# Constants in three groups, score banks evicted by one engine each, and a last stage with eight banks

### What does this kernel compute?

```python
# x: (16, 512, 128) float32; 16 heads of width 8; 32 experts, 4 per token, capacity 1280
def _attn_block(x, ...):
    out = _layernorm(x, g1, b1);  x = x + (out @ (sf_w * mask).T + sf_b)
    out = _layernorm(x, g2, b2)
    scores = einsum('bhqd,bhkd->bhqk', q, k) / sqrt(D)
    att = relu(scores) * causal
    att = att / (sum(att, axis=-1, keepdims=True) + 1e-09)
    x = x + (einsum('bhqk,bhkd->bhqd', att, v) ... @ wo.T + bo)
    out = relu(_layernorm(x, g3, b3) @ ff1_w.T + ff1_b)
    return x + (out @ ff2_w.T + ff2_b)

def _moe(x, wg, w1, w2, w3, sw1, sw2, sw3):
    w, idx = _gate(xf, wg)              # group-limited top 4 of 32
    ...                                  # rows go to slots of their experts
    out = einsum('ech,ehd->ecd', silu(xe @ w1) * (xe @ w3), w2) * buf_w
    y = zeros(...).at[buf_tok].add(out)
    z = silu(xf @ sw1) * (xf @ sw3) @ sw2
    return y + z

x = _layernorm(x + _attn_block(x, ...))
x = _layernorm(x + _moe(x, ...))
```

### What does the change do?

There are three parts. (1) The constants are split into `first`, `qkv` and `rest`, each with its semaphore, and each engine waits for a group where it first reads it. The memsets of the stacks move from GpSimd to VectorE, others move to later slots, and the stack transfers are issued part by part, query and key in turn. (2) Each slot now holds score blocks of one kind: diagonal blocks alone (evicted by VectorE alone, two instructions) or others alone (evicted by ScalarE alone). The attention matrices are laid out by head. The context matmuls start two slots later. (3) In the last stage VectorE adds the four rows fully, TensorE does two identity matmuls in place of three, eight banks rotate in place of four, and the reciprocal root on GpSimd follows three batches behind.

```diff
-PE_AT = {... "pv": (3, 5, 6, 5), ...}
+PE_AT = {... "pv": (5, 6, 7, 7), ...}
-POOL_AT = {"xsf": -23, ...}
+POOL_AT = {"xsf": -21, ...}
...
-        CONST_IN = 16 * len(consts)
+        FIRST_IN, QKV_IN = 16 * len(first_sp + first_act), 16 * len(qkv_sp + qkv_act)
+        REST_IN = 16 * len(rest_sp)
...
-                    for stack, parts, order, ready in (
-                            (QS, QP, PARTS_Q, (q01_ready, q2_ready, q3_ready)),
-                            (KS, KP, PARTS_K, (k01_ready, k2_ready, k3_ready))):
-                        for part in range(3):
+                    for part in range(3):
+                        for stack, parts, order, ready in (
+                                (QS, QP, PARTS_Q, (q01_ready, q2_ready, q3_ready)),
+                                (KS, KP, PARTS_K, (k01_ready, k2_ready, k3_ready))):
...
-            nc.gpsimd.memset(KS[0][:, :, :], 0.0).then_inc(setup_pool, 1)
-            pool.wait_ge(const_in, CONST_IN)
...
-                    if isinstance(b.n, int) and b.n == -1 and s in (4, 14):
-
-                        nc.gpsimd.memset((QS, KS)[s == 14][1][:, :, :], 0.0).then_inc(second_zeroed, 1)
...
+            nc.vector.memset(QS[0][:, :, :], 0.0).then_inc(stacks_zeroed, 1)
+            nc.vector.memset(KS[0][:, :, :], 0.0).then_inc(stacks_zeroed, 1)
...
+                if (n, s) == (-1, 9):
+                    nc.vector.memset(QS[1][:, :, :], 0.0).then_inc(stacks_zeroed, 1)
+                    nc.vector.memset(KS[1][:, :, :], 0.0).then_inc(stacks_zeroed, 1)
...
             def mask_group(b, s):
 
                 hg, j = divmod(s, 5)
+                if j not in DIAGONAL:
+                    return
...
-                nc.vector.scalar_tensor_tensor(out=dst, in0=src, scalar=0.0, in1=mask, op0=ALU.max, op1=ALU.mult
-                                               ).then_inc(relu_dve, 1)
+                for side in range(SIDES):
+                    last = nc.vector.scalar_tensor_tensor(
+                        out=att_diagonal(hg, side, h),
+                        in0=SC[:, 2 * (s % 2) + side, :].rearrange("p (k q) -> p k q", k=TILES),
+                        scalar=0.0, in1=CAUSAL[:, 0:P].unsqueeze(1).to_broadcast([P, TILES, P]),
+                        op0=ALU.max, op1=ALU.mult)
+                last.then_inc(relu_dve, 1)
...
             def relu_group(b, s):
 
                 hg, j = divmod(s, 5)
-                act.wait_ge(relu_dve, SLOTS * b.n + s + 1)
-                if j == 0:
+                if j in DIAGONAL:
+                    return
+                act.wait_ge(sc_ready, SLOTS * b.n + s + 1)
...
+                if j in DIAGONAL:
+                    for key in range(TILES):
+                        for side in range(SIDES):
+                            last = block(DIAGONAL.index(j), side, key * P, key, key, 1)
+                elif j in WIDE:
+                    for key in range(2):
+                        for side in range(SIDES):
+                            last = block(WIDE.index(j), side, 2 * P * key, key, 2, 2)
                 else:
-                    for pair_at in range(2):
-                        block(4 * hg + 2 * pair_at, bank, 2 * P * pair_at, 2)
-                        last = block(4 * hg + 2 * pair_at + 1, bank + 1, 2 * P * pair_at, 2)
+                    for h in range(2):
+                        for key in (0, 2):
+                            for side in range(SIDES):
+                                last = block(h, side, 2 * P * h + P * (key // 2), key, key + 1, 1)
...
-        SUM_BANK = [SC[:, i, :] for i in range(4)]
+        SUM_BANK = [*T_BANK, *H1_BANK, *H3_BANK, *OUT_BANK]
...
-                if b > 0:
-                    rstd(b - 1)
-            rstd(NB - 1)
+                if b >= 3:
+                    rstd(b - 3)
...
+                a = b - 1
+                if 0 <= a < NB:
+                    y = Y4[a % YDEEP]
+                    dve.wait_ge(high_ready, a + 1)
+                    dve.wait_ge(low_ready, a + 1)
+                    nc.vector.tensor_tensor(y[:, :, 0, :], y[:, :, 0, :], y[:, :, 2, :], ALU.add
+                                            ).then_inc(four_ready, 1)
...
-                pe.wait_ge(high_ready, b + 1)
-                nc.tensor.matmul(SUM_BANK[b % DEEP], IDENT[:, :], ZX[:, b, :, :], start=True, stop=False)
-                nc.tensor.matmul(SUM_BANK[b % DEEP], IDENT[:, :], y[:, :, 0, :], start=False, stop=False)
-                pe.wait_ge(low_ready, b + 1)
-                nc.tensor.matmul(SUM_BANK[b % DEEP], IDENT[:, :], y[:, :, 2, :], start=False, stop=True
+                nc.tensor.matmul(SUM_BANK[b % SUMS], IDENT[:, :], ZX[:, b, :, :], start=True, stop=False)
+                pe.wait_ge(four_ready, b + 1)
+                nc.tensor.matmul(SUM_BANK[b % SUMS], IDENT[:, :], y[:, :, 0, :], start=False, stop=True
                                  ).then_inc(total_done, 1)
```

More of the change, by code:

```diff
@@ L202, in build @@
         LC = ctx.enter_context(nc.psum_tensor("LC", [P, 512], FP32))
-        const_in, filled = sem("const_in"), [sem(f"filled{i}") for i in range(3)]
+        first_in, qkv_in, rest_in, filled = sem("first_in"), sem("qkv_in"), sem("rest_in"), [sem(f"filled{i}") for i in range(3)]
         x_in = [sem("x_in0"), sem("x_in1")]
@@ L228, in build, with att_head, att_diagonal, att_wide @@
         sc_ready, relu_act, relu_dve = sem("sc_ready"), sem("relu_act"), sem("relu_dve")
+        def att_head(hg, side, h):
+            return ATT[hg % 2][:, SIDES * side + h, :]
+        def att_diagonal(hg, side, h):
+            return att_head(hg, side, h).rearrange("p (k q) -> p k q", k=TILES)[:, :, 0:P]
+        def att_wide(hg, h):
+            return ATT[hg % 2][:, h::2, 2 * P:8 * P].rearrange("p s (k q) -> p s k q", k=2)[:, :, :, 0:2 * P]
+        def att_rest(hg):
+            return ATT[hg % 2][:, :, :].rearrange("p s (k q) -> p (s k) q", k=2)[:, :, P:2 * P]
         pv_done, o_saved, ot_done, ctx_ready = sem("pv_done"), sem("o_saved"), sem("ot_done"), sem("ctx_ready")
@@ L239, in build, with by_side @@
             "rws_ready", "row_ready", "idx_ready"))
[L241 to L249, removed]
-        CONST_IN = 16 * len(consts)
-        SETUP_POOL, SETUP_DVE = 16, 12
+        def by_side(dst, src):
+            return [(dst[SIDES * 32 * i:SIDES * 32 * (i + 1), :],
+                     src.rearrange("(d h i) o -> i d h o", d=DH, i=SIDES)[i]) for i in range(SIDES)]
+        first_sp = [(SFT[:, :], sfT), (G1[:, :], g1)]
+        first_act = [(MASKT[:, :], maskT), (B1[:, :], b1), (SFB[:, :], sf_b.partition_broadcast(P))]
+        qkv_sp = [(H1[:, 0, 0:D], wqT), (G2[:, :], g2), *by_side(BQ, bq), (WV[:, :], wvT)]
+        qkv_act = [(H1[:, 1, 0:D], wkT), (B2[:, :], b2), *by_side(BK, bk), (BV[:, :], bv.partition_broadcast(P))]
+        rest_sp = [(BO[:, :], bo.partition_broadcast(P)), (FF2B[:, :], ff2_b.partition_broadcast(P)), (WO[:, :], woT),
+                   (FF1[:, :], ff1T), (G3[:, :], g3), (FF2[:, :, :], ff2T.rearrange("(c f) d -> f c d", f=P)),
+                   (B3[:, :], b3), (FF1B[:, :], ff1_b), (WG[:, :], wgT), (SW1[:, :], sw1), (SW2[:, :], sw2),
+                   (SW3[:, :], sw3)]
+        FIRST_IN, QKV_IN = 16 * len(first_sp + first_act), 16 * len(qkv_sp + qkv_act)
+        REST_IN = 16 * len(rest_sp)
+        SETUP_POOL, SETUP_DVE = 15, 7
         BANDS = ((0, TILES), (TILES, 2 * TILES), (2 * TILES, CT))
@@ L260, in _ @@
             sp.dma_start(X[0][:, :, :], x_v[0]).then_inc(x_in[0], 16)
-            for dst, src in consts[0::2]:
-                sp.dma_start(dst, src, allow_slow_non_contiguous=True).then_inc(const_in, 16)
+            for dst, src in first_sp:
+                sp.dma_start(dst, src, allow_slow_non_contiguous=True).then_inc(first_in, 16)
+            for dst, src in qkv_sp:
+                sp.dma_start(dst, src, allow_slow_non_contiguous=True).then_inc(qkv_in, 16)
+            for dst, src in rest_sp:
+                sp.dma_start(dst, src, allow_slow_non_contiguous=True).then_inc(rest_in, 16)
             def iteration(b):
@@ new lines, in _, with set_up @@
+            nc.vector.memset(KS[0][:, :, :], 0.0).then_inc(stacks_zeroed, 1)
+            def set_up(n, s):
+                if (n, s) == (-2, 18):
+                    dve.wait_ge(first_in, FIRST_IN)
+                    nc.vector.tensor_tensor(SFW[:, :], SFT[:, :], MASKT[:, :], ALU.mult).then_inc(sfw_ready, 1)
+                if (n, s) == (-1, 1):
+                    dve.wait_ge(qkv_in, QKV_IN)
+                    for i, weight in enumerate((WQ, WK)):
+                        nc.vector.tensor_copy(weight[:, :].rearrange("p (i d h) -> p i d h", i=SIDES, d=DH),
+                                              H1[:, i, 0:D].rearrange("p (d h i) -> p i d h", d=DH, i=SIDES)
+                                              ).then_inc(qk_weights, 1)
+                if (n, s) == (-1, 9):
+                    nc.vector.memset(QS[1][:, :, :], 0.0).then_inc(stacks_zeroed, 1)
```

(80 more changed lines are left out.)

115 lines of the change are left out of this document (60 added, 55 removed).

### Where does the old version spend its time?

How to read it: one execution, slowest core, us unless ns; L and a number is a source line. 1 busy time by engine, 2 the same in 40 slices (tenths; PEclk the granted TensorE clock), 3 DMA queues, 4 the chain that set the end, 5 groups by cost and what they waited for, 6 DMA issues and landing times. The chain is left out here.

```text
span 1371.6 us, 21519 instructions
## 1 busy us (share of the span) xinstructions
PE 1001.2 (73%) x6736; PEld 564.0 (41%) x6736; DVE 764.1 (56%) x2789; ACT 530.7 (39%) x931; POOL 898.3 (65%) x1014
## 2 busy tenths in 40 slices
PE   1578877978887888888888540599787787882175
PEld 0224434434443443344344320477665665661021
DVE  4346786677777777777777540254443443331075
ACT  0356654554455455545545210233222222220033
POOL 4423455776777677667666667377777777777565
PEclk9999999999999999999999765799899899897598
DMA  2576776542544254334333111766446445331493
GB/s 56 140 197 182 186 203 163 164 118 85 141 114 122 85 143 111 111 101 113 112 102 112 55 61 53 202 187 193 122 129 180 118 139 168 111 92 36 143 379 117
DMA packets 232221, 183.30 MB, mean 134 GB/s; under 512 B 20934, under 2 KB 211528, under 8 KB 232112
## 3 DMA queue, kind: packets, MB, share of 16 engines
q1 hardware_dynamic: 123232, 96.29, 24.4%
q10 hardware_dynamic: 86352, 48.08, 12.9%
q0 software_dynamic: 22528, 37.56, 8.9%
HBM read 63.43 MB, written 97.81 MB: 118 GB/s over the span
## 5 line engine op out<-in xcount | busy, mean ns | idle before, releaser
L1080 POOL DMA_INDIRECT y<-OUTB,IDS x320 | 311.0, 972 | 116.6 <-issue 95.3
L719 ACT ACTIVATE ATT<-SC 128x512 f32<-128x512 f32 (+1 forms) x320 | 218.3, 684 | 302.0 <-DVE ATT L495 295.6
L349 POOL DMA_INDIRECT slots<-ROWS,IDX x256 | 257.6, 1006 | 68.6 <-issue 68.4
L495 DVE SCALAR_TENSOR_TENSOR ATT<-SC,CAUSAL 128x512 f32<-128x512 f32 (+1 forms) x320 | 184.1, 576 | 103.0 <-PE SC L861 102.4
L898 PE MATMUL O<-ATT,VONE 128*9 128x512 f32 (+3 forms) x2048 | 186.2, 460 | 0.3 <-ACT OSB L724 0.3
L861 PE MATMUL SC<-QS,KS 64*128 64x512 bf16 (+3 forms) x1024 | 130.5, 316 | 18.4 <-DMA KS<-KP 14.5
L1118 ACT ACTIVATE SH<-SC 128x256 f32<-128x256 f32 (+1 forms) x128 | 62.8, 490 | 205.2 <-PE LA L1229 152.3
L1237 PE MATMUL LC<-W,HT 128*128 128x128 f32 x384 | 63.7, 310 | 56.5 <-DVE HT L1171 56.5
L331 POOL TENSOR_TENSOR VE<-MV,EPS 128x4 f32<-128x4 f32 x64 | 13.3, 207 | 125.1 <-DVE MV L465 124.6
L861 PEld LDWEIGHTS SC<-QS,KS 64*128 64x128 bf16 x1024 | 34.6, 95 | 141.6 <-ACT ATT L719 64.4
L1237 PEld LDWEIGHTS LC<-W,HT 128*128 128x128 f32 x384 | 59.3, 218 | 79.0 <-DVE HT L1171 70.0
(11 more groups left out here) (173 smaller groups left out, 2023.4 us busy)
## 6 DMA issues: line engine op xcount, KB each, us to landing
LIST<-slots SPq DMA_DIRECT2D x32, 805.0 KB
slots<-FILL ACTq DMA_DIRECT2D x64, 322.0 KB, 4.4
y<-FILL ACTq DMA_DIRECT2D x32, 512.0 KB
Y<-y SPq DMA_DIRECT2D x16, 1024.0 KB, 9.6
QS<-QP SPq DMA_DIRECT2D x96, 128.0 KB
KS<-KP SPq DMA_DIRECT2D x96, 128.0 KB
W<-in_w_dram SPq DMA_DIRECT2D x96, 64.0 KB
slots<-FILL ACTq DMA_DIRECT2D x32, 161.0 KB
```

Source lines behind the costliest of these rows:

```text
L349: pool.indirect_dma_start(out=slots[:, :], out_offset=bass.IndirectOffsetOnAxis(ap=IDX[f.par][:, tile, k:k + 1], axis=0), in_=ROWS[f.par][ ...
L495: nc.vector.scalar_tensor_tensor(out=dst, in0=src, scalar=0.0, in1=mask, op0=ALU.max, op1=ALU.mult).then_inc(relu_dve, 1)
L719: nc.scalar.activation(dst, src, ACT.Relu).then_inc(relu_act, 1)
L1080: pool.indirect_dma_start(out=y4[:, :], out_offset=bass.IndirectOffsetOnAxis(ap=IDS[q][:, tile:tile + 1], axis=0), in_=OUTB[q][:, tile, :] ...
```

### What were the times without the change?

| | us |
|---|---|
| median of 3 runs | 1379.32 (1371.39 to 1386.19) |
| the profiled execution | 1373.54, span 1371.6 |
| busy: TensorE matmul, VectorE, ScalarE, GpSimd | 1001.2, 764.1, 530.7, 898.3 |
| mean granted TensorE clock | 0.89 of full speed |

### Faster or slower?

Change in run time: -3.2%.

The kernel after took 1335.7 us in the median of 4 runs (1331.74 to 1339.08), the kernel before 1380.98 us; the ratio is 0.968, 95% interval 0.962 to 0.974. The profiled executions took 1373.54 us (span 1371.6) and 1331.74 us (span 1330.0).

A forecast was written before the change was run, and what follows sets the result against it. The prediction took TensorE, the busiest engine, to bound the loop, with fixed costs at the start and the end. Its terms were 1379 - 15 (start) - 8 (last stage) - 4 (loop) = 1352 us, range 1322 to 1378.

The forecast's parts named there:

- the three stretches: Whole kernel: fixed costs at the start and the end, and one steady loop with a double-edged effect; all three net savings.
- forecast minus 15: Start: 12 us from beginning statistics near 5 us, with the first group apart, and 3 us from earlier key parts.
- The step that every engine waits for the last constant: Start: every engine waits until 12.9 us for the last constant; a separate first group lets statistics begin near 5 us.
- the term of 3 us for the transfers in the order of parts: Start: first scores follow the last key transfer, at 50.96 us; earlier key parts save 3 us.
- the 1.1 of the forecast: Start: first normalisation takes 3.98 us beside a GpSimd memset; its four instructions take 1.11 us later on.
- forecast minus 8: Last stage: each batch falls from 4.20 to 3.7 us, 16 x 0.5 = minus 8 us.
- a circle of TensorE, VectorE and GpSimd: Last stage: TensorE, VectorE's statistics and three GpSimd operations form a circle that turns every 4.20 us.
- eight banks break it: Last stage: eight banks break the circle, leaving VectorE's 3.8 us, or 2.7 without the collision; 3.7 per batch taken.
- The forecast of a turn of 3.7 us: Last stage: VectorE's two additions, statistics and a shift of 1.22 us beside GpSimd's addition give 3.8; 3.7 taken.
- forecast minus 4: Loop, 50 to 830 us: ScalarE's wait for VectorE's mask goes, against 1024 score matmuls becoming 2048; minus 4 us net.
- the rival: Loop: 1024 more loads and starts, 40 to 50 ns each, add 45 us; time near 1400 us; slower by over 1%: 0.10.
- little of ScalarE's idle time sets the end: Loop: ScalarE idled 302 us before its relu, but TensorE only 18.4 us before scores, 14.5 of it for a transfer.

### Why was the prediction right, and where it was not?

The forecast was 1352 us in a range of 1322 to 1378, faster; 1335.7 us was measured, 45 us under the kernel before where 27 were forecast. The direction and the three stretches were right, two of the three terms were too small, and the cause given for the last stage was wrong.

The main cause of the outcome: three stretches became shorter by 13.3, 14.0 and 12.7 us, and no single one sets it. (a) The start no longer waits for the last constant. (b) In the loop each pair of score banks has one evicting engine, which takes VectorE out of 12 of 20 slots; this part of the change alone brought 9 us by the medians. (c) In the last stage the reciprocal root follows three batches behind and the shift four; that alone took the stage from 80.7 to 71.5 us.

**Start, forecast minus 15: 13.3 measured.** The step that every engine waits for the last constant was right: the first statistics began at 5.11 us in place of 14.45, 9.3 of the 13.3 us. The first score matmul moved from 51.0 to 37.7 us. In the profiled execution of the kernel before the engines were let go at 12.9 us, when the last constant had landed. In the traces of three other kernels with the same start, the engines were let go at 16.2 to 17.2 us and the first score matmul stood at 54.2 to 55.3 us, while the four traces with the new start have it at 37.7 to 38.7. Against those, the new start is worth 16 to 18 us, so its share of the 45 us between the medians is probably larger than the 13.3 of the two traces. The parts of the new start, the groups of constants and the moved memsets, were not run apart. Within it, the term of 3 us for the transfers in the order of parts was too large: with that order undone the first score moved by 0.9 us. The normalisation came down to 1.95 us, not to the 1.1 of the forecast, as GpSimd's addition to `X` (1.27 us) starts 0.17 us before it; the memset that ran beside it before (3.52 us, from 17.07 us) is gone.

**Last stage, forecast minus 8: 12.7 measured, by another mechanism.** The forecast saw a circle of TensorE, VectorE and GpSimd, and held that eight banks break it. This step failed, and that the stage became faster all the same was luck: the lag of the root was in the change too, and the forecast gave it no share. With four banks in place of eight, and all else of the change, the turn stayed at 3.26 us and the stage at 68.2 us. The circle was of two engines: VectorE's aggregation (0.38 us), GpSimd's `FVE` (0.56) and root (1.02), VectorE's shift (1.22, beside GpSimd's addition), its statistics (0.88), aggregation again. The sum is 4.06 us of a turn of 4.20, and TensorE is not in it. It could have been read before: VectorE waited 1.19 us in each turn for the root (its `FSHIFT` row), and GpSimd 1.31 us in each turn for the aggregation, which is one batch deep. Setting the root three batches and the shift four behind, with four banks and three identity matmuls, gave 9.2 of the 12.7 us. The other 3.3 us (71.5 to 68.2, with four banks in both), less than two executions can differ by, are put down to the addition that moved from TensorE to VectorE, the main other difference in this stage; with the lag alone the turns were uneven, 2.6 to 4.1 us, and GpSimd waited up to 1 us for the load of `Y`. This was not run apart.

The forecast of a turn of 3.7 us was a sum of VectorE's operations with a colliding shift of 1.22 us. After, the shift takes 0.15 us; it is the first addition that meets GpSimd's and takes 1.46 us in place of 0.66. VectorE's sum is 1.46 + 0.68 + 0.15 + 0.88 + 0.38 = 3.55 us, and yet a turn takes 3.27, because recorded times overlap at their edges. GpSimd's 3.25 us fill the turn as well. The page "SBUF — State Buffer" of the Trainium skill, section "SBUF: two separate sides", describes a port pair that VectorE, in an operation with two inputs from SBUF, and GpSimd hold in turn for a whole instruction. The trace agrees: VectorE's addition begins 0.35 us after GpSimd's of 1.26 us and ends 0.55 us after it.

**Loop, forecast minus 4: 14.0 us in the trace.** Three steps lie in it. That the doubled score matmuls could cost up to 45 us was the rival: 2048 score matmuls in the kernel before, with all else as it was, gave a ratio of 0.997 and a loop of 713.5 us against 712.4. One block of 512 columns in each half of the rows took 0.39 us uncut and 0.41 us as eight matmuls with eight loads. In the kernel after the mean of one matmul is 241 ns in place of 316, that of a load 97 in place of 95, and TensorE is busy with them for 129.6 us in place of 130.5, so the doubled loads are hidden. The page "TensorE: Matmul & The Clock Gate" of the Trainium skill, section "The mechanism", says that a weight load overlaps a running matmul when their row groups differ. The rows here show that the loads are hidden, and not beside the matmuls of which rows.

That little of ScalarE's idle time sets the end, because TensorE idled only 18.4 us before scores, was true of that wait (18.5 us after), but the step took it for the whole of TensorE's part. In the last eight sequences, 18.9 us shorter, TensorE idled 9.7 us less in all and was busy 9.2 us less, at a granted clock of 0.96 in place of 0.93. The forecast had a term for neither.

How VectorE comes into it is shown in part. When VectorE was made to wait for scores again in every slot, with nothing else changed, the median rose by 8.5 us and the loop by 12.9; when ScalarE was made to wait for VectorE's mask, the median rose by 1.6 us. So freeing VectorE's queue matters more than freeing ScalarE. Its wait for scores had fallen from 69.8 to 7.4 us (110 to 740 us), while that for TensorE's transposes ahead of `DEN` rose from 7.9 to 74.3. The tempting next step, that TensorE gained because its waits for VectorE's `CTX` and `NORM_D` fell from 31.1 to 3.2 us, does not hold: with VectorE's waits put back they stayed at 3.4 us, and with the later context matmuls alone that for `CTX` fell from 17.6 to 4.8 us in a loop that was 23.7 us longer. With VectorE's waits put back, 5.9 of the 6.7 us in the last eight sequences were busy time of TensorE for the same matmuls, at a clock of 0.94 in place of 0.96. What lowers the clock there stays open.

The third step was missing: the context matmuls one or two slots later. Alone they lengthened the loop by 23.7 us, 18.8 of them in the first seven sequences. Against it the new use of the banks brings 26 us by the traces and some 31 by the medians.

That leaves a rest. The bank kinds and the later context matmuls, without the other parts, brought 9 us by the medians, and a loop of 710.1 us in the trace; in the kernel after the loop is 698.4 us. Of the 11.7 us between the two traces, 10.7 lie in the first seven sequences (309.0 and 298.3 us). The order of the stack transfers may hold some of it: with the old order and four banks in the last stage the loop was 703.9 us. The granted clock may hold some, too: over those seven it was 0.92 and 0.94. This was not separated.

### What carries over to other kernels?

A queue that meets a wait in every slot of a software pipeline holds all its side work behind it; here such waits on VectorE, with no work added, cost 8.5 us. Ask of each engine not only how long the others wait for it at this point, but what stands behind the wait in its own queue, and who needs that. Then test the answer: a wait that shrank is no proof, as the time can move to another wait or into busy time at a lower clock. When two engines alternate in a loop, find the circle by following each idle row to its releaser, and add the durations: here they made up 4.06 of a turn of 4.20 us, and more distance between the batches gave 9.2 us while buffers on a third engine gave nothing. And split a change before you price it: here the later context matmuls cost 24 us and the banks' new use gave back 26 (by the traces), which no net number shows.

### What did the runs show of the hardware that was not expected?

The loop after is steady to 0.1 us: each of its last eight sequences takes 44.4 or 44.5 us. In the kernel before they take 45.8 to 47.5. The granted clock differs too. Over these eight sequences it was 0.93 before and 0.96 after. With levels of 1.2 and 2.4 GHz, 0.93 is some 52 us of 374.5 at the lower one, and 0.96 some 28 us of 355.5. TensorE was busy 84% of the one stretch and 86% of the other. In some of the runs made from the kernel after, single late sequences take 2.0 to 2.5 us longer. With VectorE's waits put back, two of the last nine took 46.9 us. One of them, and the one of 44.7 us ahead of the other (us, then busy us and count of TensorE's matmuls, its weight loads, VectorE, ScalarE and GpSimd, granted clock, DMA share, GB/s):

```profile
361.29:408.19 46.90, 41.00 (x383) 21.64 (x379) 35.36 (x139) 23.45 (x32) 32.88 (x39) 0.89 0.40 114
```

```profile
452.81:497.46 44.65, 38.20 (x383) 19.94 (x379) 36.20 (x138) 23.46 (x32) 32.92 (x39) 0.96 0.41 119
```

TensorE is busy 2.8 us longer for the same 383 matmuls, at 0.89 in place of 0.96, and idles 0.55 us less. So the extra time lies in matmuls at the lower level of the clock. What makes the clock fall there, no run here tells.

In the early part the clock differs more between kernels. Windows of the first sequences, with the bank kinds alone:

```profile
55.00:290.00 235.00, 190.90 (x1810) 96.54 (x1806) 148.40 (x530) 114.08 (x153) 101.98 (x119) 0.91 0.70 171
```

and before:

```profile
55.00:290.00 235.00, 191.99 (x1619) 90.01 (x1619) 160.24 (x606) 128.10 (x208) 114.33 (x133) 0.96 0.67 176
```

0.91 against 0.96 is 0.05 of 235 us, some 12 us of TensorE's full speed, of the 16.4 us by which the first seven sequences are longer. With the later context matmuls alone the clock there was 0.95 and the seven sequences were longer still (311.4 us), so the clock is not the whole of it.
